# Where VectorE and ScalarE copy a tile's products in their in-order queues: a DLRM tower on one core

**Trace summary.** The page is one execution under the profiler, slowest core; times in us unless marked ns, Lnnn a source line. Parts: engine busy times, 40 slices in busy tenths (PEclk is TensorE's granted clock), DMA queues, the critical chain, the costliest instruction groups (busy, mean ns, idle before and its releaser), DMA issues.

```text
span 124.1 us, 2619 instructions
## 1 busy us (share of the span) xinstructions
PE 104.6 (84%) x1028; PEld 88.2 (71%) x1028; DVE 77.3 (62%) x132; ACT 72.7 (59%) x176; POOL 67.4 (54%) x72
## 2 busy tenths in 40 slices
PE   0069999999999999999996059689997869999983
PEld 0037577686686776889895059589997769999872
DVE  2069999999989989997204950298079141840101
ACT  4289289998999888983106900494079301992222
POOL 2678788788788887778878787878600000000000
PEclk9999999999999999999999955999999999999999
DMA  3996754752755699420212121212100000000000
GB/s 86 281 238 126 207 151 110 207 186 74 209 152 162 190 348 368 155 67 25 63 48 62 44 63 46 65 42 63 48 26 0 0 3 5 0 0 5 0 0 1
DMA packets 4342, 12.18 MB, mean 98 GB/s; under 512 B 1661, under 2 KB 1661, under 8 KB 4202
## 3 DMA queue, kind: packets, MB, share of 16 engines
q1 hardware_dynamic: 2128, 7.30, 20.4%
q0 software_dynamic: 2048, 4.20, 12.8%
q10 hardware_dynamic: 154, 0.51, 1.3%
HBM read 12.01 MB, written 0.00 MB: 97 GB/s over the span
## 4 chain that ended last, share of the span: by engine, by line
PE 78%; DVE 13%; DMA 3%; issue 2%; ACT 1%; SPq 0%; DVEq 0%; ACTq 0%
PE bank L461 15%; PE bank L468 15%; PE bank L506 15%; DVE prods L295 8%; PE bank L373 8%; PE bank L397 6%; PE bank L436 5%; PE bank L448 5%; DMA ids_rows<-ids_look 3%; DVE vecs_t L282 3%; PE bank L371 3%; PE bank L490 2%; PE bank L484 2%; DVE one_hot L549 2%; PE bank L412 2%
## 5 line engine op out<-in xcount | busy, mean ns | idle before, releaser
L334 POOL DMA_INDIRECT vecs<-tbl,idx x64 | 66.5, 1039 | 21.4 <-issue 18.6
L549 DVE TENSOR_TENSOR one_hot<-bank,row_of 125x2048 fp32r<-125x2048 f32 (+1 forms) x21 | 36.4, 1776 | 5.6 <-PE bank L448 4.8
L295 ACT COPY prods<-bank 32x128 f32<-32x128 f32 (+5 forms) x80 | 17.4, 236 | 19.0 <-PE bank L506 17.6
L295 DVE COPY prods<-bank 32x128 f32<-32x128 f32 (+5 forms) x80 | 19.1, 254 | 9.4 <-PE bank L506 7.5
L506 PE MATMUL bank<-vecs_t 128*64 128x54 f32 x512 | 18.5, 239 | 6.8 <-DVE prods L295 5.7
L506 PEld LDWEIGHTS bank<-vecs_t 128*64 128x64 f32 x512 | 18.1, 154 | 7.7 <-issue 6.5
L461 PE MATMUL bank<-one_hot,table_hi 125*128 125x512 f32 x74 | 20.8, 428 | 1.3 <-DVE one_hot L549 1.3
L468 PE MATMUL bank<-one_hot,table_lo 125*128 125x512 f32 x74 | 19.4, 404 | 0.0
L282 DVE COPY vecs_t<-bank 128x512 f32<-128x512 f32 (+2 forms) x14 | 8.3, 611 | 17.5 <-PE bank L436 17.5
L461 PEld LDWEIGHTS bank<-one_hot,table_hi 125*128 125x128 f32 x74 | 14.3, 203 | 4.7 <-issue 2.0
L468 PEld LDWEIGHTS bank<-one_hot,table_lo 125*128 125x128 f32 x74 | 13.3, 188 | 5.4 <-issue 2.9
(11 more groups left out here) (33 smaller groups left out, 64.3 us busy)
## 6 DMA issues: line engine op xcount, KB each, us to landing
table<-tbl SPq DMA_DIRECT2D x7, 448.0 KB
w_sb<-w SPq DMA_DIRECT2D x1, 1536.0 KB, 8.6
table<-tbl SPq DMA_DIRECT2D x2, 560.0 KB
vecs<-tbl,idx POOLq DMA_INDIRECT x64, 3.4
w_sb<-w SPq DMA_DIRECT2D x1, 512.0 KB, 9.3
table<-tbl ACTq DMA_DIRECT2D x1, 448.0 KB
table<-tbl SPq DMA_DIRECT2D x7, 52.0 KB
dense_rows<-dense SPq DMA_DIRECT2D x1, 256.0 KB, 6.4
```

The source lines that it names most:

```text
L295: return copy(dst.rearrange("p c (k b) -> p c k b", k=BANKS), src.rearrange("p k c b -> p c k b"))
L334: nc.gpsimd.indirect_dma_start(out=vecs[:, t % KEEP, g, i, :], out_offset=None, in_=tables[f], in_offset=bass.IndirectOffsetOnAxis(ap=idx[ ...
L549: nc.vector.tensor_tensor(one_hot[0:TP, k % HOT:k % HOT + n, :], ids.to_broadcast([TP, n, B]), rows.to_broadcast([TP, n, B]), ALU.is_equal ...
```

**Timings so far.**

| | before |
|---|---|
| measured time, median of 3 runs | 127.12 us (126.41 to 127.92) |
| the profiled execution's own time | 125.93 us |
| its span in the trace | 124.1 us |
| PE busy | 104.6 us (84%) |
| DVE busy | 77.3 us (62%) |
| ACT busy | 72.7 us (59%) |
| POOL busy | 67.4 us (54%) |

**Task.**

```python
# 512 samples, 26 embedding tables of 128 columns
e = jnp.stack([tbl_0[ids[:, 0]], ..., tbl_25[ids[:, 25]]], axis=1)
combined = jnp.concatenate([dense_features[:, None, :], sparse_features], axis=1)   # 512 x 27 x 128
interactions = jnp.einsum('bnd,bmd->bnm', combined, combined)
interactions_flat = interactions[:, _TRIU_I, _TRIU_J]                               # 351 pairs
z = jnp.concatenate([dense_features, interactions_flat], axis=1)
h = jnp.concatenate([z, r_dense_features], axis=1)
h = jnp.maximum(h @ W_top1 + b_top1, 0.0)      # 607 -> 512
h = jnp.maximum(h @ W_top2 + b_top2, 0.0)      # 512 -> 256
y = h @ W_top3                                 # 256 -> 1
```

**Change tried.** VectorE copies the products of tile 0 ahead of the slots of turn 9, sums the weights ahead of the products of tile 1, and copies the slots of turn 11 behind them. ScalarE copies the products of tile 0 ahead of the sums of the last lookup's second half, and takes over the slots of turn 14. TensorE's list stays as it is.

```diff
-VECTOR_TURNS = [1, 3, 5, 7, 8, 9, 10, 11, 12, 13, 14, 15]
+VECTOR_TURNS = [1, 3, 5, 7, 8, 9, 10, 11, 12, 13, 15]
...
 VECTOR_STEPS = [
-    ("turn", 7), ("turn", 8), ("turn", 9), ("products", 0), ("turn", 10), ("turn", 11), ("weights", 0),
-    ("products", 1), ("turn", 12), ("products", 2), ("turn", 13), ("turn", 14), ("turn", 15), ("products", 3),
+    ("turn", 7), ("turn", 8), ("products", 0), ("turn", 9), ("turn", 10), ("weights", 0), ("products", 1),
+    ("turn", 11), ("turn", 12), ("products", 2), ("turn", 13), ("turn", 15), ("products", 3),
     ("layer3", 0), ("layer3", 1), ("layer3", 2), ("layer3", 3),
 ]
 SCALAR_STEPS = [
-    ("products", 0), ("products", 1), ("layer1", 0), ("products", 2), ("layer1", 1), ("layer2", 0), ("products", 3),
+    ("products", 0), ("look half", 1), ("products", 1), ("layer1", 0), ("products", 2), ("layer1", 1), ("layer2", 0),
+    ("turn", 14),
+    ("products", 3),
...
                 else:
-                    for h in range(2):
-                        act.wait_ge(half_ok, h + 1)
-                        move_sums(j, slice(TILES // 2 * h, TILES // 2 * (h + 1)), looked_up_half[h])
+                    slots_of_half(0)
+
+            def slots_of_half(h):
+                act.wait_ge(half_ok, h + 1)
+                move_sums(LAST, slice(TILES // 2 * h, TILES // 2 * (h + 1)), looked_up_half[h])
...
             for step, t in SCALAR_STEPS:
-                if step == "products":
+                if step == "turn":
+                    copy_slots(act, nc.scalar.copy, slots_act, t)
+                elif step == "look half":
+                    slots_of_half(t)
+                elif step == "products":
```

**Outcome.** New time over old: 0.9401, so faster.

| | before | after |
|---|---|---|
| measured time, median of 10 runs | 126.47 us (125.21 to 128.48) | 120.9 us (118.15 to 121.69) |
| ratio | | 0.9401, 95% interval 0.9345 to 0.9457 |
| the profiled execution's own time | 125.93 us | 118.3 us |
| its span | 124.1 us | 116.5 us |
| PE busy | 104.6 us (84%) | 102.4 us (88%) |

The kernel is 6.0% faster by the ratio, while the two medians alone give 4.4%. The reason is that three of the ten timed runs after took 118.15 to 118.66 us and the other seven 120.48 to 121.69: the ratio is taken over the quick runs of both kernels, the median lies among the slow ones.

What follows compares the result with a forecast made beforehand. The path was taken to alternate between TensorE and the product copies. Products 1 start 3.8 us sooner, full clock adds 2.3, products 2 come 7.4 sooner; about 7.5 off 127.12 gives 119.6 us, range 118.4 to 121.8.

Steps and rivals of the forecast that it cites:

- the sum: Whole kernel: all steps of the forecast together take about 7.5 us off 127.12 us.
- The main cause: Tile 0's product copies: start at 63.65 instead of 67.28 us, so tile 1's products can start 3.8 us sooner, at 68.95.
- The clock: Tile 1's products: full clock after about 1.9 us idle, 4.06 instead of 6.33 us, another 2.3 us.
- The weights and turn 11: VectorE around tile 1's products: weights summed in its gap, turn 11 copied behind; products 2 near 79.0 instead of 86.44 us.
- The strongest way to no gain: GpSimd's gathers land later than read, tile 3 starts where it did: about 127.3 us; chance of within 1% 0.04.
- The tail: Behind tile 3's products to the end: claimed untouched by the change.

**Why the prediction was right.**

The forecast was 119.6 us, from 127.12, a factor of 0.941. Measured were 120.9 us in the median and a ratio of 0.9401 (0.9345 to 0.9457). The trace's span fell from 124.1 to 116.5 us, 7.6 us, where the sum was 7.5. The mechanism was the one forecast, but that the time and the factor were met so closely is partly luck. The forecast started from the median of three runs, 127.12 us, where ten gave 126.47. And no run took about 119.6: three took 118.15 to 118.66 us and seven 120.48 to 121.69, so the medians fell by 5.57 us only. The forecast had no term for this spread; whether the change has a part in how often a run is late is not shown. Step by step, in the profiled executions:

- **The main cause: TensorE waited for copies of tile 0's products that were ready to be made 3.7 us earlier.** The products ended near 63.6 us, but VectorE's queue held the slots of turn 9 (transposed gathers of tile 2) in front of the copies, and ScalarE's the second half of the last lookup, both of which come from TensorE only after 66 us. VectorE began its copies at 67.28 and ScalarE at 66.64. The forecast was that the copies start at 63.65, as soon as the products end, and that tile 1's products start at 68.95. Its reasoning named VectorE's queue only; ScalarE's copies had to move too, which it took for granted with the change. They started at 68.93 instead of 72.78. Measured from the start of tile 0's products, which the executions have at different times, the gain is 13.22 - 9.60 = 3.62 us. With the products of tile 0 copied ahead on both engines and everything else left as before, the kernel took 120.41 us, a ratio of 0.9598 (0.9517 to 0.9679), and the same 9.60 us. With VectorE's copies alone moved, the distance was still 11.94 us, as tile 1's products then waited 4.43 us for ScalarE, so 1.28 of the 3.62 us come with VectorE's part and the other 2.34 only once ScalarE's is there.
- **The clock gave 2.27 us more.** The forecast took the 128 matmuls of tile 1 from 6.33 to the other tiles' 4.06 us, since TensorE would be idle 1.9 us instead of 5.71. It was idle 2.09 us, the clock stayed at its 2.4 GHz level and they took 4.06 us. With 20 extra matmuls in the long idle time of the kernel before, and nothing moved, they took 4.07 us with the copies as late as ever, and the stretch from the start of tile 0's products to the end of the span fell from 64.54 to 62.28 us. The mean granted clock was 1.000 in all ten timed runs of that kernel and 0.972 or 0.973 in all 19 of the kernel before, though its ratio of 0.9948 (0.9886 to 1.0009) shows no gain that can be told. So the idle time of TensorE is the cause of the low clock, and in the trace it accounts for 2.27 of the 7.6 us. Perhaps not every execution gets all of it: three of the ten timed runs of the kernel after had a mean granted clock of 0.986, where the profiled one had 1.000, and where in those three it fell is not shown.
- **The weights and turn 11 gave about 1.3 us.** The forecast had this step inside its start of tile 2's products, 79.0 us, and they started at 79.06. Layer 1 of tile 0 no longer waits 1.58 us behind the copy of turn 11's slots and the sum of the weights, and VectorE copies tile 1's products at once. A new and shorter wait takes its place: turn 11's slots are now copied behind those products, and tile 2's products wait 0.58 us for them. From tile 1's products to tile 2's it took 13.66 us before, 11.39 with tile 0's products alone moved and 10.13 with the whole change: 2.27 us are the clock, 1.26 the weights and turn 11. With this part alone put into the kernel before, it took 125.71 us, a ratio of 0.999 (0.9944 to 1.0036), though in its trace the distance is 12.00 us. Its own price was thus seen in traces, not in times.
- **Turn 14 on ScalarE gave 0.2 us.** The forecast set no term for it. Turn 15's slots on VectorE need not wait behind it: 14.38 us from tile 2's products to tile 3's became 14.16, and stayed 14.37 where only turn 14, turn 11 and the weights were put back. With turn 11 and the weights moved and turn 14 left on VectorE it was 14.39, so the 0.2 us goes with turn 14, which was not moved alone.
- **The gathers didn't limit, but nearly.** The strongest way to no gain was that the gathers of GpSimd, unchanged in pace, hold tile 3 back. The last was issued at 88.41 us, and the gathers from 49.5 us on landed 2.7 to 3.1 us after issue, which makes an estimate of 91.1 to 91.5. The eight transposes of turns 14 and 15 ran from 91.36 without a gap (1.07 us in all, 1.08 before), and the four that need the last gather are the second half of them.
- **The tail was untouched**, as forecast: 23.28 us from tile 3's products to the end in both kernels.

3.62 + 3.53 + 0.22 us make 7.37; the other 0.23 us is that tile 0's products happened to start at 59.33 instead of 59.56.

**What to carry to other kernels.**

In an in-order queue, look for a step that is ready while the one ahead of it still waits for the engine that will need the ready step's result; check each engine that shares such a step, since moving VectorE's copies alone left 4.43 us of the wait. Where the trace shows TensorE's clock fall in the wait (here in idle times of 5.71 and 4.43 us, and not in the profiled one of 2.09), closing it returns more than the wait. Compare kernels by distances from an event that the change can't touch, when the start varies more than a part of the change is worth, and keep the claim to what those distances show: here 1.3 and 2.3 us could be read in single traces and in no ratio of times.

**What the runs showed of the hardware.**

What an idle time of TensorE costs the matmuls behind it is not settled by its length alone. The same 128 matmuls took 6.33 us behind 5.71 us of idle time in the kernel before, 5.93 behind 5.79 with the weights and turn 11 alone moved, 5.37 behind 4.43 with VectorE's copies alone moved, and 4.06 behind 2.09 in the kernel after.

The speed of TensorE's first matmuls differs from execution to execution, and most of the difference in start goes with it. The rows give duration in ns (least, median and most), then first and last start in us. The same eight matmuls of the first lookup, 125x512, in the kernel after:

```profile
L470 PE MATMUL bank<-one_hot,table_lo x8: 389/393/499, 13.7 to 15.4; 125*128 125x512 f32 x8
```

and in the kernel with VectorE's copies alone moved:

```profile
L468 PE MATMUL bank<-one_hot,table_lo x8: 628/628/796, 14.6 to 17.7; 125*128 125x512 f32 x8
```

The eight ahead of them took 628 ns in the median in both. The second kernel thus stayed at the slow pace for eight matmuls more, and its products of tile 0 started at 62.42 us instead of 59.33. Of these 3.09 us, 0.73 lie ahead of the first lookup matmul (9.77 against 9.04) and 2.36 behind it. The other execution with a late start, 61.05 us with the weights and turn 11 alone moved, also had a median of 628 ns in these eight; the four with a start of 58.92 to 59.56 us had 391 to 397. The windows give a granted clock of 1.00 in all of them, so that a low clock is behind the 628 ns is an inference from the durations. The Trainium skill says in "TensorE: Matmul & The Clock Gate", Part 1, that the number of slow matmuls at the start varies between runs of one kernel, and that single events of the clock gate in a trace are not to be fully trusted. The durations here agree with both. What decides which start an execution gets was not tried.
